# Cross attention with layer norm: a GpSimd sum moved by one step, q and k of batch 1 exchanged, weight transfers issued by another engine

## The edit

GpSimd's add_bias of the last batch runs in step 15 and not in step 14, so after the triangles of step 14. In step 0 the q of batch 1 is projected into bank A and in step 1 the k, where it was k and then q; the waits follow. ScalarE issues only the first halves of Wq and Wk; the second halves and Wv are issued by SyncE, after the first half of Wq has landed and ahead of the inputs of batch 1 (whose issue waited for the first half of Wk).

```diff
@@ -351,7 +351,10 @@
                 sp.dma_start(out[b, :, :].rearrange("(t p) e -> p t e", p=P), z[p][:, :, :]).then_inc(s_out[p], 16)
 
             load(0)
-            sp.wait_ge(s_wk, 16)
+            sp.wait_ge(s_wq, 16)
+            for dst, src, s in ((wq, WqT, s_wq1), (wk, WkT, s_wk1)):
+                sp.dma_start(dst[:, :, P:E], src[:, P:E].rearrange("(c p) e -> p c e", p=P)).then_inc(s, 16)
+            sp.dma_start(wv[:, :, :], WvT.rearrange("(c p) e -> p c e", p=P)).then_inc(s_wv, 16)
             load(1)
             load_x(0)
             sp.dma_start(wo[:, :, :], WoT.rearrange("(c p) e -> p c e", p=P)).then_inc(s_wo, 16)
@@ -446,7 +449,7 @@
                 b, j = m // 2, m % 2
                 if j == 0 and has(b - 1):
                     add_bias(b - 1)
-                if m == M - 2:
+                if m == M - 1:
                     add_bias(L)
                 if j == 0 and has(b - 3):
                     scale_and_shift(b - 3)
@@ -603,7 +606,7 @@
                     project_v(0, A)
                     spread_max(0)
                     pe.wait_ge(s_v, 1)
-                    project_k(1, A)
+                    project_q(1, A)
                     continue
 
                 if j == 0 and has(b - 2):
@@ -619,8 +622,8 @@
                     after(pe, s_yx, b - 2)
                     project_k(b + 1, A)
                 elif m == 1:
-                    pe.wait_ge(s_k, 1)
-                    project_q(1, A)
+                    pe.wait_ge(s_q, 2)
+                    project_k(1, A)
                 elif b < L:
                     pe.wait_ge(s_q, 2 * (b + 1))
                     project_v(b + 1, A)
@@ -643,7 +646,7 @@
                 elif j == 0:
                     pe.wait_ge(s_k, b + 1)
                 elif m == 1:
-                    pe.wait_ge(s_q, 2)
+                    pe.wait_ge(s_k, 1)
                 else:
                     pe.wait_ge(s_v, b + 2)
                 pv_early(2 * m - 1, O_ps[1])
@@ -764,11 +767,8 @@
                     nc.scalar.activation(z[p][:, i, :], y[p][:, i, :], ACT.Identity, bias=shift[p][:, i:i + 1],
                                          scale=rstd[p][:, i:i + 1]).then_inc(s_z0, 1)
 
-            for e, sq, sk in ((0, s_wq, s_wk), (1, s_wq1, s_wk1)):
-                for dst, src, s in ((wq, WqT, sq), (wk, WkT, sk)):
-                    act.dma_start(dst[:, :, e * P:(e + 1) * P],
-                                  src[:, e * P:(e + 1) * P].rearrange("(c p) e -> p c e", p=P)).then_inc(s, 16)
-            act.dma_start(wv[:, :, :], WvT.rearrange("(c p) e -> p c e", p=P)).then_inc(s_wv, 16)
+            for dst, src, s in ((wq, WqT, s_wq), (wk, WkT, s_wk)):
+                act.dma_start(dst[:, :, 0:P], src[:, 0:P].rearrange("(c p) e -> p c e", p=P)).then_inc(s, 16)
             act.wait_ge(s_warm, 1)
             nc.scalar.activation(act_warm[:, :], warm[:, 0:1], ACT.Exp).then_inc(s_act_warm, 1)
             act.wait_ge(s_odd, 1)
@@ -783,7 +783,7 @@
                     take_v(0, A)
                     exp(0, 0)
                     exp(0, 1)
-                    take_k(1, A)
+                    take_q(1, A)
                     continue
                 if j == 0 and has(b - 2):
                     take_attn(b - 2, Bk)
@@ -795,7 +795,7 @@
                     if j == 0:
                         take_k(b + 1, A)
                     elif m == 1:
-                        take_q(1, A)
+                        take_k(1, A)
                     else:
                         take_v(b + 1, A)
                 take_o(2 * m - 2, O_ps[0], s_oa)
```

## The program it belongs to

```python
qh = (q @ Wq.T).reshape(B, S, H, dh).transpose(0, 2, 1, 3)   # q = res = x
kh = (k @ Wk.T)...                                           # k = v = ctx
vh = (v @ Wv.T)...
scores = jnp.einsum('bhqd,bhkd->bhqk', qh, kh) / math.sqrt(dh)
scores = jnp.where(mask_pad == 0, NEG, scores)
scores = jnp.tril(scores)
scores = jnp.where(scores == 0, NEG, scores)
attw = jax.nn.softmax(scores, axis=-1)
out = jnp.einsum('bhqk,bhkd->bhqd', attw, vh)
out = out.transpose(0, 2, 1, 3).reshape(B, S, E)
out = out @ Wo.T + bo
return layer_norm(out + res, gamma, beta)
```

## Where the time went without the edit

| what | value |
|---|---|
| time, median of 3 runs | 169.6 us (169.35 to 170.57) |
| time of the profiled execution | 169.82 us |
| span of the profiled execution | 168.0 us |
| TensorE busy | 144.2 us (86%) |
| VectorE busy | 121.9 us (73%) |
| ScalarE busy | 91.0 us (54%) |
| GpSimd busy | 82.2 us (49%) |
| TensorE busy between 140 and 145 us | 1.72 of 5.00 us |
| TensorE's first use of the second half of Wq | 9.64 us |
| granted TensorE clock, 0 to 145 us / 145 to 152 us / 152 to 168 us | 1.00 / 0.76 / 0.83 |

### Profiler output for the unedited kernel

How to read it: one execution, slowest core, us unless ns; L and a number is a source line. 1 busy time by engine, 2 the same in 40 slices (tenths; PEclk the granted TensorE clock), 3 DMA queues, 4 the chain that set the end, 5 groups by cost and what they waited for, 6 DMA issues and landing times.

```text
span 168.0 us, 3270 instructions
## 1 busy us (share of the span) xinstructions
PE 144.2 (86%) x1231; PEld 96.1 (57%) x1231; DVE 121.9 (73%) x187; ACT 91.0 (54%) x123; POOL 82.2 (49%) x128
## 2 busy tenths in 40 slices
PE   7898979995999999999999999999999776587611
PEld 7766646663666666656665666666666454363500
DVE  6166564868465898689968896789678987576593
ACT  1327373757249364957395738682878272374300
POOL 5001408050805054874487458746774707989230
PEclk9999999999699999999999999999999999879985
DMA  4895000500060003202230213010101000010203
GB/s 134 271 245 194 4 0 0 187 4 0 0 187 4 2 2 119 72 0 66 89 100 0 66 54 134 4 62 16 47 4 62 2 4 0 2 62 0 66 0 125
DMA packets 10815, 10.05 MB, mean 60 GB/s; under 512 B 680, under 2 KB 10800, under 8 KB 10800
## 3 DMA queue, kind: packets, MB, share of 16 engines
q1 hardware_dynamic: 9440, 9.05, 17.2%
q10 hardware_dynamic: 1360, 0.79, 1.6%
HBM read 7.74 MB, written 2.10 MB: 59 GB/s over the span
## 4 chain that ended last, share of the span: by engine, by line
PE 66%; DVE 10%; ACT 8%; POOL 7%; issue 7%; DVEq 0%; POOLq 0%; ACTq 0%
PE m_ps L479 18%; PE m_ps L548 9%; PE m_ps L497 8%; PE s_ps L507 8%; PE m_ps L576 5%; PE s_ps L513 4%; PE m_ps L555 4%; ACT prob L745 4%; POOL prob L384 3%; PE s_ps L582 3%; ACT o_sb L752 3%; PE m_ps L568 2%; DVE stats L885 2%; POOL xbo L405 2%; DVE y L880 2%
## 5 line engine op out<-in xcount | busy, mean ns | idle before, releaser
L831 DVE TENSOR_SCALAR_CACHE_REDUCE s_copy<-s_ps 128x3072 bf16<-128x3072 f32 x16 | 53.7, 3354 | 16.8 <-PE s_ps L507 16.8
L384 POOL TENSOR_SCALAR_AFFINE_SELECT prob<-prob 128x512 f32<-128x512 f32 (+1 forms) x47 | 35.5, 784 | 54.3 <-ACT prob L745 54.3
L745 ACT ACTIVATE prob<-s_ps,bias 128x2048 f32<-128x2048 f32 (+1 forms) x32 | 47.5, 1537 | 4.0 <-DVE bias L837 4.0
L507 PE MATMUL s_ps<-qz,kT_b 32*128 32x256 f32 (+1 forms) x192 | 32.6, 492 | 2.2 <-ACT prob L745 1.6
L842 DVE TENSOR_TENSOR all_nonzero<-s_copy,all_nonzero 128x3072 bf16<-128x3072 bf16 x16 | 27.9, 1747 | 0.0
L548 PE MATMUL m_ps<-prob,v 128*32 128x256 f32 x240 | 19.7, 398 | 4.6 <-POOL prob L384 3.2
L507 PEld LDWEIGHTS s_ps<-qz,kT_b 32*128 32x128 f32 x192 | 16.0, 189 | 13.3 <-ACT prob L745 7.6
L513 PE MATMUL s_ps<-qz,kT_b 32*128 32x256 f32 x128 | 23.0, 435 | 0.1
L752 ACT COPY o_sb<-m_ps 128x256 f32<-128x256 f32 x30 | 11.2, 372 | 12.2 <-PE m_ps L555 12.2
L479 PE MATMUL m_ps<-xT_b,wq 128*128 128x256 f32 x64 | 16.3, 395 | 1.3 <-ACT o_sb L752 1.2
L497 PE MATMUL m_ps<-wv,cT_b 128*128 128x256 f32 x64 | 15.9, 392 | 0.4 <-ACT o_sb L752 0.2
(11 more groups left out here) (89 smaller groups left out, 179.3 us busy)
## 6 DMA issues: line engine op xcount, KB each, us to landing
xT_b<-in_xT_dram SPq DMA_DIRECT2D x8, 256.0 KB, 3.5
cT_b<-in_cT_dram SPq DMA_DIRECT2D x8, 256.0 KB, 3.6
x_b<-in_x_dram SPq DMA_DIRECT2D x8, 256.0 KB, 3.0
out_dram<-z SPq DMA_DIRECT2D x6, 256.0 KB, 2.1
wq<-in_WqT_dram ACTq DMA_DIRECT2D x2, 128.0 KB, 4.2
wk<-in_WkT_dram ACTq DMA_DIRECT2D x2, 128.0 KB, 4.5
wv<-in_WvT_dram ACTq DMA_DIRECT2D x1, 256.0 KB, 4.5
wo<-in_WoT_dram SPq DMA_DIRECT2D x1, 256.0 KB, 4.1
```

Source lines behind the costliest of these rows:

```text
L384: pool.affine_select(out=diag, in_=diag, compare_op=ALU.is_ge, fill=0.0, base=0, pattern=[[0, n] for n in free] + [[1, P]], channel_multip ...
L507: return nc.tensor.matmul(s_ps[:, EARLY_BANK[strip], at:at + (heads.stop - heads.start) * S], kT_b[p][rows, j, 0:P], qz[p][rows, j, heads, ...
L745: nc.scalar.activation(prob[m % 2][:, part], s_ps[:, :, :].rearrange("p a n -> p (a n)")[:, part], ACT.Exp, bias=bias[m % 2][:, :], scale= ...
L831: nc.vector.tensor_scalar(s_copy[m % 2][:, :], s_ps[:, :, :].rearrange("p a n -> p (a n)"), SCALE, None, ALU.mult, ALU.max, accum_out=gmax ...
```

## Expected

The prediction took a chain crossing engines near the end as the bound. Moved sum 2.0, exchange 0.5 and weight transfers 0 summed to 2.5 us of 169.6, giving 167.1 us, range 166.2 to 168.5.

## Timing with the edit

New time over old: 0.992, so faster.

| | before | after |
|---|---|---|
| time, median of 11 runs | 169.73 us (169.35 to 170.70) | 168.62 us (167.52 to 170.27) |
| ratio to before | | 0.992 (95% interval 0.9893 to 0.9946) |
| time of the profiled execution / its span | 169.82 / 168.0 us | 168.49 / 167.0 us |

The kernel became 1.1 us faster by the medians. By the ratio it is 0.8%, with an interval from 0.5% to 1.1%. (The ratio leaves out the three slowest executions after, 170.2 to 170.3 us, whose mean granted clock of 0.961 was also the lowest.)

A forecast was written before the change was run, and what follows sets the result against it.

The forecast's parts named there:

- within 1%: Outcome class for the whole change's time against the kernel before; chance 0.17, beside faster 0.78 and slower 0.05.
- The ceiling of 2.3 us at the last bias: Before the last bias VectorE idled 2.33 us for TensorE's transpose; its earlier work does not move, so 2.3 us at most.
- 2.0 us of it reach the end: Moved GpSimd add of x and bo: 2.0 us counted, part perhaps lost under VectorE's long logical operation.
- 0.5 us from the exchange: Step 1, second product with v: 0.57 us wait for q's evacuation goes, about 0.1 paid in step 0; gain 0.5 us.
- 0 us from the weight transfers: Second halves leave SyncE at about 5.0, land at about 9.5, before first use at 9.64; earlier first halves bring nothing: 0.
- The strongest counter-case: Halves 1.5 to 2 us late, and GpSimd's moved sums, held by VectorE, delay the last cuts: about 171.5 us.

The follow-up runs named there:

- sums behind cuts, gap filled: Changed kernel with GpSimd's gamma and beta sums of batch 4 behind the last cuts in step 15, and 9 warming products, against the kernel before: 166.52 us, ratio 0.9828.

## Review

### Why the prediction was right in direction and too large

**What sets the measured outcome.** The forecast was 2.5 us of gain. It came to 1.1 us by the medians. The time, 168.62 us, lies 0.1 us above the forecast range (without the three slowest executions the median is 168.51, at its edge), and 0.8% is in the outcome "within 1%", to which the forecast gave only 0.17. The exchange of the q and k projections of batch 1 carries most of the gain: alone it took 168.78 us against 169.74 (ratio 0.9952). GpSimd's moved sum carries next to none (169.47 us alone, ratio 0.9983, which can't be told from 1), and the weight transfers issued by SyncE none (169.63 us, ratio 1.0006). The moved sum did bring the last bias 2.4 us forward, but this was lost again behind it: 1.1 us to a GpSimd sum that ran beside a VectorE operation, and 1.5 to 1.7 us to TensorE's clock, which fell to 1.2 GHz on products of the last chain.

**The ceiling of 2.3 us at the last bias.** The prediction took the idle time of VectorE in front of it, 2.33 us, as the most that the moved sum can win. This was right. With the sum moved alone, the last bias came 3.95 us after the start of the maxima of step 15 and not 6.36, so 2.4 us earlier, and VectorE no longer stood idle in front of it.

**2.0 us of it reach the end.** This is the step that failed: the prediction counted 2.0 us of the 2.3 at the end, and measured alone the moved sum gave 0.3 us. It saw one of the two losses, and too small (0.3 us); the other it put at nothing.
- The first is GpSimd under VectorE. In the changed kernel VectorE's long logical operation runs from 143.74 to 145.48. GpSimd's second beta sum starts 0.08 us after it, at 143.82, and takes 2.24 us, where the first took 0.72:

```profile
143.82 2.24 POOL L431 TENSOR_TENSOR z<-z,beta_b 128x256 f32<-128x256 f32 x1
```

  Only then comes the scale of batch 6, and only then the last cuts. The wait itself is not new: in the kernel before the first small operation of that scale had it (1.64 us where 0.22 is usual). Now the scale starts after it. From the last bias to the product behind the cuts it became 5.80 us from 4.73, 1.1 us lost. With the gamma and beta sums put behind the cuts it was 4.71 us again. The Trainium skill, "SBUF — State Buffer", section "Who interferes with whom", says that a VectorE instruction with two inputs in SBUF and a GpSimd instruction that reads SBUF exclude each other for the whole instruction, and that the one issued second waits for the end of the first. The logical operation has two such inputs, and the trace agrees: the sum, 0.72 us long by itself, ends 0.58 us after it.
- The second is TensorE's clock. TensorE is now done with its own work earlier, but still waits for the last cuts: 2.54 us idle, where it was 1.36. Before, it had its long wait (3.20 us) earlier, up to 144.74 us. The clock fell behind that wait too, but it was back at 2.4 GHz when the last products with v and the count products came (us, busy of PE, PEld, DVE, ACT, POOL, granted clock):

```profile
146.00:148.00 2.00, 1.94 (x18) 1.02 (x11) 0.62 (x4) 0.74 (x3) 1.51 (x4) 0.50 0.00 0
...
152.00:154.00 2.00, 1.89 (x24) 0.87 (x28) 1.90 (x7) 1.01 (x3) 1.93 (x4) 1.00 0.00 0
```

  After, the granted clock fell to 1.2 GHz as the count products and the last products with v ran (0.55 from 151 to 153.5 us), and all of these lie in the chain that ends last. From the cuts to the last copy it took 4.76 us and not 3.03, 1.7 us lost. With ten more warming products in the gap, which nobody waits for, the clock stayed up, the stretch took 3.08 us, and the time fell from 168.62 to 167.31 us. With the sum moved alone the same filling brought 169.47 down to 168.21 us. The Trainium skill, "TensorE: Matmul & The Clock Gate", section "HAM oscillation — how this bites in real kernels", describes this pattern for waits on transfers: a wait between groups of products lets the clock fall, and the next group pays. The trace agrees, with a wait of 2.54 us for GpSimd in that place.

In the profiled execution of the changed kernel the moved sum comes to 2.4 - 1.1 - 1.7 us, that is -0.4. In the trace of the sum moved alone it is 2.4 - 1.1 - 1.5 us, -0.2. Timed alone it gained 0.3 us by the medians (169.47 against 169.74), with an interval that holds zero.

**0.5 us from the exchange.** The prediction said that a wait of 0.57 us for the q copy goes and that about 0.1 us may be paid in step 0. This was right, at the low edge of what was measured: alone, the way from the maxima of step 1 to those of step 2 became 0.54 us shorter (8.91 to 8.37 us), with nothing paid in step 0, and the interval of the whole is 0.5 to 1.1 us. Why the medians differ by 0.96 us and not by 0.54 stays open.

**0 us from the weight transfers.** Right in the sum. The reason given was narrower than the truth: the halves were forecast to land at about 9.5, just ahead of their use at 9.64. Issued behind the first transfers and not among them, they took 2.2 us to landing, so they were there at about 6.8 and 7.2.

**The strongest counter-case** (halves 1.5 to 2 us late, and cuts delayed by as much as they had won) had the right mechanism for GpSimd with half of its size, and the wrong one for the transfers.

**What the two profiles show and the change did not do.** The profiled execution after led by 1.6 us from steps 3 to 5 and trailed by 0.51 us from the start. Neither needs the change. At the start both execute the same instructions, and the first four products begin at 5.12 us in both, but they took 1.20 us before and 1.71 us after: the clock came up later, seen in the products' durations alone (the granted clock shows 1.00 there). Over all eight traces, whose instructions from step 3 to 5 are the same, with the same wait of TensorE of 1.37 us there (us):

| | clock comes up early | | | | late | | | |
|---|---|---|---|---|---|---|---|---|
| kernel | weights alone | exchange alone | sum alone | before | after | sum alone, gap filled | sums behind cuts, gap filled | after, gap filled |
| first maxima at | 9.43 | 9.57 | 9.72 | 9.89 | 10.40 | 10.56 | 10.59 | 10.71 |
| from the maxima of step 3 to those of step 5 | 18.43 | 18.67 | 18.55 | 18.64 | 17.04 | 17.04 | 17.04 | 17.04 |

The two kernels with the sum alone, which are the same up to the last step, stand on both sides, so both courses come without any change there. Whether the change shifts the odds is not shown: all three traces with the whole change are late, and of the five others four are early. Where the clock came up early at the start, it fell after the 1.37 us wait ahead of step 4's scores; where it came up late, it did not. Whoever had set the end against the end of the two profiles would have put 1.6 us down to the change. The spans differ by 1.0 us: -0.5 from the start, +0.5 from the exchange, +1.6 from steps 3 to 5, -0.4 from the moved sum and -0.2 behind the last copy. That this is close to the 1.1 us of the medians is luck.

### What to carry to other kernels

When a wait of TensorE is taken away, ask where its idle time goes: if it is only moved on to a place in front of work that lies in the last chain, the clock can take back all that was left of the gain (in the trace of the moved sum alone 1.3 us were left, and the clock took 1.5), and a few products that nobody waits for gave it back here. When GpSimd's work is moved ahead in time, lay its new place beside VectorE's two-input operations. Compare two profiles by the distance between marks, stretch by stretch, and look at the granted clock of each stretch before a difference is given to the change.

### What the runs showed of the hardware that was not expected

- TensorE's clock fell after idle stretches of 3.20 and 2.54 us and, in four traces of eight, of 1.37 us, and not after the same 1.37 us in the other four: granted 0.87 and 0.70 in two stretches before, 1.00 after.
- The two clock events of an execution are tied: four traces of four with first maxima before 9.9 us had the fall in step 4 (18.4 to 18.7 us from the maxima of step 3 to those of step 5), four of four from 10.4 us on had not (17.04 us each). The two cancel in part: of the traces without the exchange, the three early ones have the maxima of step 5 at 53.79, 54.21 and 54.47 us, the late one at 53.55. Executions without a trace show groups of clock and time as well: with the sum moved and the gap filled, 167.4 to 167.8 us at a mean clock of 0.984 to 0.985 (as in the traced one, without the fall) and 168.2 to 168.6 us at 0.977; which course those at 0.977 took is not shown. The Trainium skill, "TensorE: Matmul & The Clock Gate", section "What's actually happening", says that the monitor behind the clock runs free and doesn't start with the kernel; that the starts of like kernels are spread from 9.43 to 10.71 agrees.
- Later weight transfers of 128 KB that were issued by SyncE when the first half of Wq had landed took 2.2 us, against medians of 4.2 to 4.5 us for the halves when ScalarE issued them and Wv between 0.80 and 2.90 us; the 256 KB of Wv took 3.0 us instead of 4.5. Whether the time of issue or the issuing engine does it is not shown.
